# Two layers of attention and feed-forward on one core: the turning of maxima moves behind products with probabilities

**Profile.** How to read it: one execution, slowest core, us unless ns; L and a number is a source line. 1 busy time by engine, 2 the same in 40 slices (tenths; PEclk the granted TensorE clock), 3 DMA queues, 4 the chain that set the end, 5 groups by cost and what they waited for, 6 DMA issues and landing times. The chain is left out here.

```text
span 1156.7 us, 23007 instructions
## 1 busy us (share of the span) xinstructions
PE 1073.0 (93%) x7400; PEld 934.1 (81%) x7400; DVE 716.7 (62%) x2246; ACT 644.4 (56%) x1504; POOL 640.6 (55%) x774
## 2 busy tenths in 40 slices
PE   4879798778899999999999999999999998999995
PEld 3557575568789999999999999999999976888884
DVE  4878787855466566665666666566665774443345
ACT  3578677846565656656565675666666554111112
POOL 2589798954545544634544453563455664644445
PEclk9899898978899999999999999999999998999998
DMA  7322131110101001101101110110110001101101
GB/s 231 96 78 85 47 96 57 30 55 1 37 1 56 24 15 56 36 0 54 36 0 54 36 50 4 36 54 0 36 54 1 1 1 55 55 28 54 54 1 73
DMA packets 28233, 50.38 MB, mean 44 GB/s; under 512 B 4211, under 2 KB 15361, under 8 KB 27267
## 3 DMA queue, kind: packets, MB, share of 16 engines
q1 hardware_dynamic: 27552, 49.26, 13.0%
q10 hardware_dynamic: 614, 0.29, 0.1%
HBM read 44.10 MB, written 5.24 MB: 43 GB/s over the span
## 5 line engine op out<-in xcount | busy, mean ns | idle before, releaser
L200 PE MATMUL bank<-XT_hi,w_hi 128*128 128x256 f32 x768 | 219.6, 286 | 0.0
L202 PE MATMUL bank<-XT_hi,w_lo 128*128 128x256 f32 x768 | 217.3, 283 | 0.0
L201 PE MATMUL bank<-XT_lo,w_hi 128*128 128x256 f32 x768 | 216.1, 281 | 0.0
L1745 ACT ACTIVATE prob<-prob,neg_max 128x128 f32<-128x128 f32 (+1 forms) x256 | 113.3, 445 | 59.8 <-DVE neg_max L1932 59.8
L200 PEld LDWEIGHTS bank<-XT_hi,w_hi 128*128 128x128 f32 x768 | 145.8, 190 | 0.0
L201 PEld LDWEIGHTS bank<-XT_lo,w_hi 128*128 128x128 f32 x768 | 145.6, 190 | 0.0
L202 PEld LDWEIGHTS bank<-XT_hi,w_lo 128*128 128x128 f32 x768 | 145.4, 189 | 0.0
L2125 POOL TENSOR_SCALAR prob<-prob,row_inv 128x128 f32<-128x128 f32 (+1 forms) x256 | 136.8, 553 | 1.0 <-DVE row_inv L1940 1.0
L2117 POOL TENSOR_TENSOR q_rot<-q_rot,sin 128x512 f32<-128x512 f32 x64 | 82.7, 1292 | 81.2 <-ACT q_rot L1712 81.2
L458 POOL TENSOR_TENSOR prob_lo<-prob,prob_hi 128x768 f16<-128x768 f32 x64 | 105.4, 1651 | 15.7 <-ACT prob_hi L615 15.7
L200 PE MATMUL bank<-wo_hi,oT_hi 128*128 128x512 f32 x256 | 106.4, 416 | 2.8 <-DVE q_sum L1908 2.1
(11 more groups left out here) (197 smaller groups left out, 3231.4 us busy)
## 6 DMA issues: line engine op xcount, KB each, us to landing
ffn_raw<-in_ffn_w_dram SPq DMA_DIRECT2D x11, 768.0 KB, 4.3
wo_raw<-in_wo_dram SPq DMA_DIRECT2D x8, 1024.0 KB, 4.8
w_raw<-in_w_dram SPq DMA_DIRECT2D x7, 1024.0 KB, 5.8
q_aug<-q_bounce SPq DMA_DIRECT2D x48, 128.0 KB, 2.7
w_raw<-in_w_dram SPq DMA_DIRECT2D x7, 512.0 KB, 4.0
q_bounce<-q_stage SPq DMA_DIRECT2D x16, 192.0 KB, 2.5
out_dram<-X SPq DMA_DIRECT2D x8, 256.0 KB, 2.0
X<-in_x_dram SPq DMA_DIRECT2D x3, 512.0 KB, 5.6
```

What stands on the lines that cost most here:

```text
L200: pe.matmul(out, lh, rh, start=first, stop=False)
L201: pe.matmul(out, lh, rl, start=False, stop=False)
L202: return pe.matmul(out, ll, rh, start=False, stop=last)
L1745: act.activation(prob[:, h, c0:c1], prob[:, h, c0:c1], ACT.Exp, bias=neg_max[:, h, qb:qb + 1], scale=-1.0, accum_out=row_sum[:, h, qb:qb + ...
```

**Starting point.**

| | before |
|---|---|
| median of 3 runs | 1155.91 us |
| profiled execution, own time | 1158.52 us |
| its span | 1156.7 us |
| mean granted TensorE clock | 0.964 |
| TensorE busy | 1073.0 us (93%) |
| VectorE, ScalarE, GpSimd busy | 716.7, 644.4, 640.6 us |

**Computes.**

```python
x = x + layernorm(L0_attn(layernorm(x), Wq, Wkv, Wo))           # x: 4 batches x 256 tokens x 512
x = x + layernorm(L0_ffn(layernorm(x), W, bias, A, Bf, coeffs, scales))
x = x + layernorm(L1_attn(layernorm(x), Wq, Wk, Wv, Wo))
x = x + layernorm(L1_ffn(layernorm(x), W_gate, W_up, W_down))

def L0_attn(h, Wq, Wkv, Wo):        # 32 heads of 16, one shared key and value head, ALiBi, causal
    q = (h @ Wq).reshape(b, s, 32, 16)
    k, v = (h @ Wkv)[..., :16], (h @ Wkv)[..., 16:]
    scores = einsum('bqhd,bkd->bhqk', q, k) * 16 ** -0.5 + slopes * (key - query)
    return einsum('bhqk,bkd->bqhd', softmax(where(causal, scores, -inf)), v).reshape(b, s, h) @ Wo

def L0_ffn(x, W, bias, A, Bf, coeffs, scales):     # a linear layer with 16 adapters of rank 16
    return einsum('bsd,od->bso', x, W) + bias + sum_e(coeffs[e] * scales[e] * (x @ A[e].T) @ Bf[e].T)

# L1_attn: 32 heads of 128 in 8 groups, rotary embedding, causal; L1_ffn: SwiGLU with 1376 channels
```

**Modification.** In `pe_step` the transpose of the maxima (`pe_max`) moves from between the scores and the late scores to behind the products with probabilities. The transpose of the outputs (`pe_oT`) moves from the end of its step to ahead of the second late scores, and VectorE's copy of it (`dve_oT`) from the start of the next step to behind the masks of the same one. VectorE's copies `dve_xT` move by one step, and several norm statistics with their GpSimd and ScalarE parts move by one to three steps. At the opening of the second layer, half of the four scores move behind a projection, and the tail's norm parts are interleaved differently.

```diff
@@ pe_step
         if i < STEPS:
             pe_scores(pe, i, 1)
-        if i >= 2 and i % 2 == 0 and i // 2 <= GROUPS:
-            pe_max(pe, i // 2 - 1, i)
+        if within(b - 1) and s in (1, 5, 9):
+            pe_oT(pe, b - 1, (s + 3) // 4, i)
+        if within(b) and s == 13:
+            pe_oT(pe, b, 0, i)
         if 0 <= p < STEPS:
             pe_late(pe, p, 1)
         if 0 <= i - LV < STEPS:
             pe_pv(pe, i - LV)
+        if i >= 2 and i % 2 == 0 and i // 2 <= GROUPS:
+            pe_max(pe, i // 2 - 1, i)
         pe_beside(pe, i, b, s)
@@ pe_beside
-        if within(b - 1) and s in (1, 5, 9):
-            pe_oT(pe, b - 1, (s + 3) // 4, i)
-        if within(b) and s == 13:
-            pe_oT(pe, b, 0, i)
@@ dve_step
-        if within(b + 1) and s == 2:
-            dve_xT(dve, b + 1, 0, E1)
-        if within(b - 1) and s in (2, 6, 10):
-            dve_oT(dve, b - 1, (s + 2) // 4)
-        if within(b + 1) and s == 4:
-            dve_xT(dve, b + 1, 1, E1)
+        if within(b + 1) and s in (3, 5):
+            dve_xT(dve, b + 1, (s - 3) // 2, E1)
...
-        if within(b) and s == 14:
-            dve_oT(dve, b, 0)
...
         if splits:
             dve_max(dve, i // 2 - 1)
+        if within(b - 1) and s in (1, 5, 9):
+            dve_oT(dve, b - 1, (s + 3) // 4)
+        if within(b) and s == 13:
+            dve_oT(dve, b, 0)
@@ dve_stats (and pool_step, act_step in step with it)
-        if finishing(b - 2) and s == 0:
+        if finishing(b - 2) and s == 2:
             dve_n3(dve, b - 2, 1)
...
-        if finishing(b - 1) and s in (12, 14):
-            t = (s - 12) // 2
+        if finishing(b - 1) and s in (12, 15):
+            t = (s - 12) // 3
             dve_n2(dve, b - 1, t)
@@ second layer, tensor, first()
-            for h in range(HG):
-                scores(pe, 0, 0, h)
+            scores(pe, 0, 0, 0)
+            scores(pe, 0, 0, 1)
             pe.wait_ge(l0["oT_out"], 2 * NB * KD)
             project_kv(pe, 1, 1)
+            scores(pe, 0, 0, 2)
+            scores(pe, 0, 0, 3)
@@ second layer, vector and first()
-        tail["dve_n2"](dve, 1)
 
         def first():
-            for h in range(HG):
-                dve_mask(dve, 0, 0, h)
+            dve_mask(dve, 0, 0, 0)
+            dve_mask(dve, 0, 0, 1)
+            tail["dve_n2"](dve, 1)
+            dve_mask(dve, 0, 0, 2)
+            dve_mask(dve, 0, 0, 3)
             dve_inverse(dve, 0, 0, 0)
+            tail["dve_n3"](dve, 0)
+            dve_inverse(dve, 0, 0, 1)
+            dve_k_cos(dve, 1, 1)
             stream.lo(dve, 0, 2 * BT, BO)
-            dve_inverse(dve, 0, 0, 1)
             stream.lo(dve, 0, 2 * BT + 1, BM[1])
-            dve_k_cos(dve, 1, 1)
             dve_k_add(dve, 1, 1)
-            both(lambda t: tail["dve_n3"](dve, t))
+            tail["dve_n3"](dve, 1)
```

More of the change, by code:

```diff
@@ L328, in finishing, with n4_steps @@
         return 0 <= b < NB - 1
+    def n4_steps(b):
+        return (4, 8) if b == NB else (4, 9)
     def oT_before(i):
@@ L486, in pool_step @@
             pool_max(pl, i // 2 - 1)
-        if finishing(b - 2) and s == 1:
+        if finishing(b - 2) and s == 0:
+            ln2.inverse(pl, (b - 2) * BT + 1, minus_half)
+        if finishing(b - 2) and s == 3:
             ln3.inverse(pl, (b - 2) * BT + 1, minus_half)
@@ L490, in pool_step @@
             ln1.inverse(pl, (b + 2) * BT + (s - 4) // 4, minus_half)
-        if finishing(b - 2) and s in (5, 9):
-            ln4.inverse(pl, (b - 2) * BT + (s - 5) // 4, minus_half)
+        if finishing(b - 2) and s - 1 in n4_steps(b):
+            ln4.inverse(pl, (b - 2) * BT + n4_steps(b).index(s - 1), minus_half)
         if finishing(b - 1) and s == 13:
@@ L495, in pool_step @@
         if finishing(b - 1) and s == 15:
-            ln2.inverse(pl, (b - 1) * BT + 1, minus_half)
             ln3.inverse(pl, (b - 1) * BT, minus_half)
@@ L499, in pool_step @@
             pool_add(pl, b - 1, 0, ln2, x1_done)
-        if finishing(b - 2) and s == 0:
+        if finishing(b - 2) and s == 1:
             pool_add(pl, b - 2, 1, ln2, x1_done)
@@ L505, in pool_step @@
             pool_normalise(pl, (i - LV) // 2 - 1)
-        if finishing(b - 2) and s in (6, 10):
-            pool_add(pl, b - 2, (s - 6) // 4, ln4, x2_done)
+        if finishing(b - 2) and s - 2 in n4_steps(b):
+            pool_add(pl, b - 2, n4_steps(b).index(s - 2), ln4, x2_done)
         if within(b + 1) and s == 9:
@@ L681, in act_step @@
             act_prob_hi(act, p)
-        if finishing(b - 2) and s == 1:
+        if finishing(b - 2) and s == 0:
+            act_a2(act, b - 2, 1)
+        if finishing(b - 2) and s == 3:
             act_a3(act, b - 2, 1)
[L684 to L689, removed]
+        if finishing(b - 2) and s - 1 in n4_steps(b):
+            act_a4(act, b - 2, n4_steps(b).index(s - 1))
+        if within(b + 2) and s in (11, 12):
+            act_a1(act, b + 2, s - 11)
+        if finishing(b - 1) and s == 13:
+            act_a2(act, b - 1, 0)
         if finishing(b - 1) and s == 15:
@@ L904, in dve_stats @@
             return ln1, (b + 2) * BT + t
-        if finishing(b - 2) and s in (4, 8):
-            t = (s - 4) // 4
+        if finishing(b - 2) and s in n4_steps(b):
+            t = n4_steps(b).index(s)
             dve_n4(dve, b - 2, t)
             return ln4, (b - 2) * BT + t
-        if finishing(b - 1) and s in (12, 14):
-            t = (s - 12) // 2
+        if finishing(b - 1) and s in (12, 15):
+            t = (s - 12) // 3
             dve_n2(dve, b - 1, t)
@@ L1774, in scalar_late @@
             act_qw(act, 0, 1, 2, 4)
-        if b == NB - 1 and s in (4, 8, 12, 14):
-            stream.pre_apply(act, 0, (4, 8, 12, 14).index(s))
+        if b == NB - 1 and s in (4, 8, 13, 15):
+            stream.pre_apply(act, 0, (4, 8, 13, 15).index(s))
     def scalar(act, ffn_opening):
@@ L1792, in first @@
             act_exp(act, 0, 0, 0)
+            tail["act_a2"](act, 0)
             act_exp(act, 0, 0, 1)
-            both(lambda t: tail["act_a2"](act, t))
             act_exp(act, 0, 0, 2)
+            tail["act_a2"](act, 1)
             act_exp(act, 0, 0, 3)
+            act_kv(act, 1, 1)
             stream.hi(act, 0, 2 * BT, BO)
             stream.hi(act, 0, 2 * BT + 1, BM[1])
-            act_kv(act, 1, 1)
             act_k_hi(act, 1, 1)
+            tail["act_a3"](act, 0)
             act_q(act, 1, 1, 0)
@@ L1803, in first @@
             act_pT(act, 0, 0, 1)
+            tail["act_a3"](act, 1)
             act_q_hi(act, 1, 1, 0)
-            both(lambda t: tail["act_a3"](act, t))
             act_q(act, 1, 1, 1)
@@ L1973, in vector_ahead @@
             stream.lo(dve, 0, s - 1, BS[s - 3])
-        if b == NB and s in (2, 5):
-            p = (s - 2) // 3
+        if b == NB and s in (2, 7):
+            p = (s - 2) // 5
             dve_part(dve, q_columns(p), p + 2, qw_hi, p + 1, qw_lo)
@@ L2142, in first @@
         def first():
-            both(lambda t: tail["pool_x1"](pl, t))
+            tail["pool_x1"](pl, 0)
             pool_norm(pl, 0, 0, 0)
+            tail["pool_n3"](pl, 0)
+            tail["pool_x1"](pl, 1)
             pool_k(pl, 1, 1)
-            both(lambda t: tail["pool_n3"](pl, t))
+            pool_norm(pl, 0, 0, 1)
+            tail["pool_n3"](pl, 1)
             pool_q(pl, 1, 1, 0)
-            pool_norm(pl, 0, 0, 1)
             pool_q(pl, 1, 1, 1)
```

**Forecast.** In the first layer's loop no engine was taken as saturated; TensorE and VectorE hold each other. Terms: 4 (maxima) - 2 (outputs) + 2.5 (opening) = 4.5 us gained, so 1151.4 us, range 1144 to 1158.5.

**Outcome.** The edit saved 1.1% of the run time.

The changed kernel takes 1141.70 us (median of 7 runs, 1140.77 to 1150.54), the kernel before 1156.86 us beside it. The ratio is 0.9892, with a 95% interval of 0.9863 to 0.9921: 12.5 us faster by the ratio, interval 9 to 16 us. The profiled execution of the changed kernel took 1148.48 us (span 1146.7 us) at a mean granted clock of 0.970, against 1158.52 us (span 1156.7 us) at 0.964. Of the seven runs, four at clocks of 0.977 to 0.978 took 1140.77 to 1141.70 us and three at 0.968 to 0.974 took 1145.54 to 1150.54 us; the profiled one is among the latter, and so above the median.

The account below looks back on a forecast made before the run.

Parts of the forecast that it names:

- the opening gives perhaps 2.5 us: Opening of the second layer: half the scores behind the projection and interleaved statistics cover perhaps 2.5 us of waits.
- The 7.6 us that the four masks were said to wait: Opening of the second layer: the four masks wait 7.6 us for TensorE, which then waits 3.7 us for masks.
- turning the maxima later takes 12.3 us of waits to about 3, and 4 us of that remain: First layer's loop: TensorE's waits ahead of the maxima's transpose fall from 12.3 to about 3 us; some 4 us gained.
- work that needs nothing of VectorE: First layer's steps: late scores and products with probabilities, about 0.8 us of TensorE work, were said not to need VectorE.
- the outputs pay about 2 us for their earlier place: First layer's steps: the outputs' transpose moves some 0.5 us ahead; 16 such transposes cost 2 us of new waits.
- over half of the freed time comes back ahead of the scores or masks: First layer's loop: VectorE is busy through most waits, so over half returns there and some 4 us remain.
- the slower outcome, VectorE's split delayed in most even steps (8 us): First layer's even steps: later transpose delays VectorE's split and next masks, 32 times 0.25 us, about 1159.5 us; slower 0.21.
- VectorE would seldom wait for the later transpose: First layer's steps: VectorE's own second mask ends about when the later maxima's transpose does, so it should seldom wait; no size.

Follow-up runs that it names:

- the first layer's part alone: The changed kernel with the old order at the opening of the second layer: 1149.02 us, ratio 0.9951 to the kernel before.

**Why the prediction was right in direction and wrong in size and place.**

**The main cause** is the new order at the opening of the second layer, not the move that the change is named after. With the new order there alone the kernel took 1149.48 us, ratio 0.9929 (0.9905 to 0.9954), so 8.2 of the 12.5 us. From TensorE's first scores of that layer to its first scores of the next unit the time fell from 35.4 to 26.9 us in the two main profiles. Three other profiles with the old order took 33.3 to 33.4 us there, so 6.4 us is the fairer difference. TensorE's waits in it fell from 7.2 us (3.7 ahead of the third scores, 3.5 ahead of the transpose of normed rows) to 2.9 us. The rest goes with the clock. The granted clock of the stretch was 0.81 in the profile before, 0.90 in the three others and 0.94 in the changed kernel, which is 13.4 us (2 x 0.19 x 35.38), 6.7 us (2 x 0.10 x 33.4) and 3.2 us (2 x 0.06 x 26.87) at the lower of its two levels.

**Step: the opening gives perhaps 2.5 us.** This is the term that was mis-sized most; it measured 8.2 us. TensorE's 3.7 us ahead of the third scores were read rightly. The 7.6 us that the four masks were said to wait were not: 5.57 of them stand ahead of the first mask of the next unit (at 307.21 us), behind the 3.5 us wait of TensorE for the normed rows, which the prediction did not count. The interleaved norm parts shorten that second wait. With only the scores split, TensorE's 3.7 us went, its next wait grew from 3.5 to 4.9 us, and the kernel gained only 2.1 us (ratio 0.9982, 0.9962 to 1.0002). The prediction also took a wait at its own length. Missing was what follows it: TensorE's clock fell at its waits, and matmuls that never waited took longer.

The timeline shows this around the third scores (start us, duration us, operation, idle time before it). Before:

```profile
275.01 0.29 DVE L1932 CUSTOM_DVE_ANT_0 prob<-bank,causal 128x128 f32<-128x128 f32 x1
...
276.06 0.45 PE L200 MATMUL bank<-k_hi,q_hi 128*128 128x128 f32 x1 [3.71 <-DVE neg_max L1932]
...
278.76 0.41 PE L200 MATMUL bank<-XT_hi,w_hi 128*128 128x256 f32 x1
278.97 0.41 PE L201 MATMUL bank<-XT_lo,w_hi 128*128 128x256 f32 x1
```

After, with the projection's products in the place of the wait:

```profile
273.04 0.28 DVE L1940 CUSTOM_DVE_ANT_0 prob<-bank,causal 128x128 f32<-128x128 f32 x1
...
273.06 0.28 PE L200 MATMUL bank<-XT_hi,w_hi 128*128 128x256 f32 x1
273.18 0.28 PE L201 MATMUL bank<-XT_lo,w_hi 128*128 128x256 f32 x1
...
274.47 0.22 PE L200 MATMUL bank<-k_hi,q_hi 128*128 128x128 f32 x1
```

The same kind of product starts every 0.21 us behind the wait and every 0.12 us without it. In ten us at either place (stretch, length, busy us and count of TensorE, its weight loads, VectorE, ScalarE and GpSimd, granted clock, DMA share, GB/s), before and after:

```profile
275.00:285.00 10.00, 8.94 (x52) 8.97 (x53) 3.19 (x19) 6.18 (x21) 4.94 (x8) 0.66 0.00 1
```

```profile
273.00:283.00 10.00, 10.00 (x88) 10.00 (x87) 7.50 (x30) 7.93 (x26) 8.28 (x16) 1.00 0.01 2
```

The Trainium skill, in the page "TensorE: Matmul & The Clock Gate", section "Part 1: The HAM clock gate", has the clock set by how busy the engine has been recently, at 1.2 or 2.4 GHz. By that rule a wait can be paid a second time in the work behind it; the trace agrees, with 0.66 in the ten us at the wait and 1.00 in its place without it. All four profiles with the old order of TensorE have a fall of the clock at the 3.7 us wait, and none of the four with the scores split has one there. How much it costs varies: the execution with a clock of 0.81 took 2 us longer than those with 0.90. Nor is a full clock always worth its time: in a kernel with the new opening and the maxima's transpose back in its old place the stretch ran at 1.00, and took the same 26.9 us, with 4.1 us of waits instead of 2.9.

**Step: turning the maxima later takes 12.3 us of waits to about 3, and 4 us of that remain.** The first half came true: no wait is left there in the changed kernel. The second failed. With this move alone the kernel was at 0.9992 (0.9975 to 1.0009) of before, and the changed kernel with this move undone took 1139.53 us, no slower than with it. The prediction called the products with probabilities work that needs nothing of VectorE. They do need it: an even step's first product waits until VectorE's output sum at the start of that step has read their bank. In the changed kernel 10.7 us of waits stand ahead of the products. That takes the other moves too, since with the maxima's move alone the products waited 0.4 us. A later transpose also sends the maxima later: alone, it raised TensorE's waits for their DMA from 1.7 to 5.4 us.

**Step: the outputs pay about 2 us for their earlier place.** The new waits are there, 3.9 us in the changed kernel, for tiles and splits as foretold. But the outputs' move as a whole was no cost. Moved alone, they made the kernel 4.4 us faster (0.9962, 0.9938 to 0.9986). VectorE empties them before the next even step, so the maxima's transpose waited 4.6 instead of 12.3 us even in its old place. The maxima's move alone brought the same waits to 4.9 us, so the two moves serve the same 12.3 us, and they do not add. Of the 4.4 us most goes with a higher clock: TensorE's waits over the steps fell only from 28.6 to 27.7 us, and 0.9 us is left when the repeated runs are compared at equal clock.

**Step: over half of the freed time comes back ahead of the scores or masks.** All of it came back. TensorE's waits from 45 to 230 us add up to 28.6 us before and 28.8 us in the changed kernel. The place was another one: the waits ahead of the scores fell from 9.9 to 5.2 us and those of VectorE's masks from 14.6 to 14.1 us; the time came back ahead of the products, the DMA and the outputs.

**Step: the slower outcome, VectorE's split delayed in most even steps (8 us).** It did not happen (and 8 us lost against 4.5 gained give 1159.4 us, not 1159.5): VectorE's waits from 45 to 230 us hold none for the turned maxima in the changed kernel. That VectorE would seldom wait for the later transpose came true.

**The sum.** Forecast were 4.5 us and 1151.4 us, with a low end of 1144; measured were 12.5 us (interval 9 to 16) and a median of 1141.7 us, below that end. The opening alone was given 2.5 us and measured 8.2 us; the first layer's part alone was given 2 us and measured 5.7 us (0.9951, 0.9920 to 0.9981). The direction of the first layer's part came out, but not by its reason, a net saving of TensorE's waits in the steps; to that extent it was luck.

**What stays open.** In the repeated runs a granted clock higher by 0.001 goes with 0.80 us less. At equal clock, worked out by this slope, 6.7 of the 12.5 us are left: 5.1 us with the opening alone, and 2.3 us with the first layer's part alone. The rest comes with a higher clock, and by which path the edits raise it is not shown. Where the first layer's part gains is not settled either. The steps themselves took 193.3 to 199.4 us in the three profiles with that part (one of them with the maxima's transpose in its old place), and 197.5 to 198.0 us in the three with none of it. The remainder of the first layer, up to TensorE's first scores of the second, took 41.2 to 43.1 us in the same three and 44.7 to 46.4 us in all five others. In that remainder VectorE's output sum now stands ahead of a split of weights instead of behind it, and TensorE's waits fell from 10.0 to 7.2 us. That these statistics and weight splits are worth something by themselves was not tried. Nor was it settled how much the maxima's move costs beside the other moves.

**What to carry to other kernels.**

Before a transpose or product is moved behind other work to hide its wait, list what that other work waits for itself: where it needs the same engine in the same step, the wait may only change its name. Add up all waits of the engine before and after, and not only the one that was aimed at. When a change touches several places, price the gap where TensorE stands idle alone ahead of the loop whose waits are many and short, and count a removed gap with the slower clock behind it. Compare stretches that begin and end at the same instruction of the engine that limits them; a cut at another engine's instruction moves with the order. A gap that ends at one engine usually has a second one right behind it: shift the small parts of the other engines that the next wait hangs on in the same edit.

**What the runs showed of the hardware.**

The same program took from 1150.91 to 1162.98 us in 21 runs of the kernel before, at mean granted clocks of 0.963 to 0.973. In the profiles the short drops of the clock fall at other steps each time, so two profiles of the same code differ by some us. The same steps took 199.44 us at 0.92 in the changed kernel and 196.04 us at 0.94 with the old opening behind them, and the same old order at the opening of the second layer took 35.38 us at 0.81 and 33.28 to 33.42 us at 0.90. A stretch is better compared with its clock beside it, and a difference of a few us needs repeated runs rather than one profile.
